# Two halves of 64 tokens on 128x64 array tiles, in place of one product of 128 tokens

## The chip, the cores and the metric

The kernel runs on one core of a Trainium2 chip. The metric is the device time of one execution in microseconds (us), as the median of several runs. TensorE (PE) multiplies; its weight loads (PEld) are recorded apart from its products. VectorE (DVE), ScalarE (ACT) and GpSimd (POOL) do the elementwise work and the gathers, and SyncE (SP) issues most of the transfers.

## The reference, cut to what matters

Two layers work on 1024 tokens (32 sequences of 32) of width 256, all in float32.

```
# layer 0: condition mix, attention, then a mixture of experts with a shared expert
x2     = rmsnorm(x1)
moe    = sum of 4 of 32 experts per token
shared = (silu(x2 @ wsg) * (x2 @ wsu)) @ wsd
x      = x + (resid + moe + shared)
# layer 1: condition mix, then 8 low-rank maps weighted by a softmax
z      = mix(x)                               # 32x32 blocks
h      = relu(z @ W1 + b1)
alpha  = softmax(h @ W2 + b2)                 # 8 weights per token
vx     = einsum('krd,bsd->bskr', V, z)        # 8 x 64 = 512 values per token
out    = einsum('bsk,bskd->bsd', alpha, einsum('kdr,bskr->bskd', U, vx))
x      = x + out
```

## The kernel before, in words

Tokens lie in 8 tiles of 128 (`NT = 8`, `P = 128`), and width 256 in two halves of 128 features (`HC = 2`). Each engine has an instruction stream of its own, written out by hand, and semaphores order the streams against each other. Results of TensorE go to the PSUM tensor `ps`, 8 banks of 512 float32 per partition.

The stages run in this order: the condition mix and first norm; queries, keys and values with rotation; attention scores (`scores`, line 1169) and attention products (`attend`, line 1193), interleaved with the projections (lines 1111, 1145) and with the output projection (`project_o`, line 1213); the second norm, the router (line 1242), the shared expert in two chunks of 512 tokens (`shared_gate_up` line 1252, `shared_out` line 1279); the table of expert tiles; 64 expert tiles (lines 1332 to 1365); and the last stage, layer 1 (lines 1421 to 1467).

`shared_out(c)` takes four tiles of 128 tokens. For each, the stationary operand is 128 hidden features by 128 tokens of `sh`, and the moving operand is `wsd_sb`, 128 by 256.

The last stage works on one token tile `i` at a time, with its steps spread over the engines:

- `mix_tokens(i)` (line 1439): two transposed mixes of the tile into bank 0, once VectorE has added the experts' rows to it (`combine`, line 1022); ScalarE copies them out (`copy_z`, line 645).
- `hidden_product(i)` (line 1449): four products of 128 by 128 columns; ScalarE applies the relu (line 652).
- `vx_product(i)` (line 1467): two products with 512 columns into bank 2 or 3, the stationary operand being 128 features by 128 tokens of `zT`.
- `alpha_product(i)` (line 1458): two products with 8 columns; VectorE and ScalarE make the softmax of them (lines 1031 to 1036 and 657), and VectorE scales `vx` by it (`scale_vx`, line 1042).
- `transpose_vx(i)` (line 1421): four transposes of 128 by 128; ScalarE copies them out in two halves (`copy_vxT`, line 664).
- `low_rank_out(i, half)` (line 1429): two products with 256 columns in each call, four in all, added up in bank 6 or 7; VectorE adds the result to the tile (`finish`, line 1048), and SyncE stores it.

TensorE's order in the loop over `i` from 1 to 6 is: vx of tile `i`, alpha of `i`, low-rank of `i - 1`, mix of `i + 1`, transposes of `i`, hidden of `i + 1`; for `i` = 6 (and for 0) hidden comes ahead of the transposes. For `i` = 0 there is no low-rank product. After the loop come alpha of 7, vx of 7, the first half of low-rank of 6, transposes of 7, and the other three halves of low-rank, of 6 and 7.

Each float32 product of the program is two pairs of weight load and matmul in TensorE's instruction stream, so that the two 512-column products of `vx_product` are the `x4` of line 1467 in a profile, and the four of `low_rank_out` the `x8` of line 1429. The two pairs stand one behind the other in the stream, ahead of those of the next product.

Two places of the kernel before use a part of the array for a product: `scores` has stationary operands of 64 rows and 32 columns, eight positions in all, whose results go to four groups of 32 partitions in each of two banks; `attend` has 32 rows and 128 columns, four positions, each with a bank of its own.

Of the kernel before, what the change touches and what calls it, by code (L numbers as in the profile page):

```python
# [7 lines left out]
B, S, H = 32, 32, 256  # L8
TOK = B * S
P = 128  # L10
NT = TOK // P
BT = P // S
HC = H // P
# [10 lines left out]
KR = NSUB * R  # L24
# [41 lines left out]
def build(nc, x, cond0, cond1, w_cond0, w_cond1, consts, ln1, ln2, wq, wk, wv, wo, gate, bias_e,  # L66
# [6 lines left out]
    with ctx:  # L73
        def sb(name, shape, dt=F32):
            return ctx.enter_context(nc.sbuf_tensor(name, shape, dt))
# [49 lines left out]
        wsd_sb = sb("wsd_sb", [P, H])  # L125
        sh = sb("sh", [P, CW])
# [41 lines left out]
        def late(n):  # L168
            free[0] += n
            assert free[0] <= at  # L170
            return arena[:, free[0] - n:free[0]]
# [9 lines left out]
        zT = late(2 * H).rearrange("p (n c t) -> p n c t", n=2, c=HC)  # L181
# [3 lines left out]
        vxT = late(2 * KR).rearrange("p (n m t) -> p n m t", n=2, m=KR // P)  # L185
# [4 lines left out]
        ut_sb = late(KR // P * H).rearrange("p (m n) -> p m n", n=H)  # L190
        vt_sb = late(HC * KR).rearrange("p (c n) -> p c n", c=HC)
# [9 lines left out]
        ps = ctx.enter_context(nc.psum_tensor("ps", [P, 8, 512], F32))  # L201
# [112 lines left out]
        def slot(job):  # L314
            n = place[job] % 2
            return ps[:, 2 * n:2 * n + 2, :]
# [34 lines left out]
        def load_blocks(eng, m, quarters):  # L351

            rows = mixd[m].rearrange("(i q) (c d) -> q c i d", q=BT, c=S)
            for q in quarters:
                eng.dma_start(wbd[S * q:S * q + S, m, :, S * q:S * q + S], rows[q]).then_inc(wbd_ready[m], 16)
# [3 lines left out]
        @block.sync  # L359
        def _(sp):  # L360
            sp.dma_start(subj[:, 0:1], cond0).then_inc(ld_subj, 16)
            sp.dma_start(subj[:, 1:2], cond1).then_inc(ld_subj, 16)
            sp.dma_start(x_first, x.rearrange("(i b) c t -> (b c) i t", b=BT)).then_inc(ld_x, 16)
            sp.dma_start(cst[:], consts).then_inc(ld_first, 16)
            sp.dma_start(ln1_sb[:], ln1).then_inc(ld_first, 16)

            sp.wait_ge(wbd_zeroed, 1)
            sp.wait_ge(mix_stored[0], 16)
            load_blocks(sp, 0, range(BT // 2, BT))
            sp.dma_start(wk_sb[:], wk).then_inc(ld_qkv, 16)  # L370
            sp.wait_ge(wbd_ready[0], 16 * BT)
            sp.dma_start(wq_sb[:], wq).then_inc(ld_qkv, 16)
            sp.dma_start(wv_sb[:], wv).then_inc(ld_qkv, 16)
            sp.dma_start(wo_sb[:], wo).then_inc(ld_wo, 16)
            for dst, src in ((gate_sb[:], gate), (bias_sb[:], bias_e.broadcast_to([P, E])),
                             (ln2_sb[:], ln2.broadcast_to([P, H])), (wsg_sb[:], wsg), (wsu_sb[:], wsu), (wsd_sb[:], wsd)):
                sp.dma_start(dst, src).then_inc(ld_router, 16)

            def load_experts(e0, e1):
                for m, w in enumerate((weg, weu)):  # L380
                    sp.dma_start(wgu_sb[:, e0:e1, :, m, :], w[:, e0:e1]).then_inc(ld_moe, 16)


            sp.wait_ge(scores_filled, len(units))
            load_experts(E_LATE, E)

            sp.wait_ge(pv_filled, 2 * len(units))
            sp.dma_start(wed_sb, wed).then_inc(ld_moe, 16)
            x_rows = xd.rearrange("(i p) t -> p i t", p=P)
            sp.wait_ge(x2s_ready, 2)  # L390
            sp.dma_start(x_rows[:, 0:CT, :], xs[:, 0:CT, :]).then_inc(xn_stored, 16)

            sp.wait_ge(*freed_by["wo", 1, 1])
            load_experts(0, E_LATE)
            sp.wait_ge(x2s_ready, 4)
            sp.dma_start(x_rows[:, CT:NT, :], xs[:, CT:NT, :]).then_inc(xn_stored, 16)
            sp.dma_start(x_again, x.rearrange("(i b) c t -> (b c) i t", b=BT)).then_inc(ld_again, 16)
            for dst, src in ((ut_sb, u_t), (vt_sb, v_t), (w1_sb, w1), (b1_sb, b1), (w2_sb, w2),
                             (b2_sb, b2.broadcast_to([P, NSUB]))):
                sp.dma_start(dst, src).then_inc(ld_l1, 16)  # L400


            def store_y(n, k):
                sp.wait_ge(y_copied, n + 1)
                sp.dma_start(yd[bass.ds(n * P, P), :], ye[:, k, :]).then_inc(y_stored[k], 16)

            with sp.Fori(0, MOE_TILES // XB) as g:
                for k in range(XB):
                    store_y(g * XB + k, k)

            o_t = out.rearrange("(i b) c t -> i (b c) t", b=BT)
            for i in range(NT):
                sp.wait_ge(final_ready, i + 1)
                sp.dma_start(o_t[i], h_sb[:, i, :]).then_inc(stored, 16)
            sp.wait_ge(stored, 16 * NT)
# [646 lines left out]

        @block.tensor
        def _(pe):
            def claim(job):

                n = place[job]
                if n >= 2:
                    pe.wait_ge(*freed_by[jobs[n - 2]])
# [12 lines left out]
            for c in range(NC):  # L1082
                for half in range(2):
                    claim(("cond", c, half))
                    y = slot(("cond", c, half))[:, 0, :].rearrange("p (i t) -> p i t", t=H)
                    for n, i in enumerate(half_tiles(c, half)):
                        last = nc.tensor.matmul(y[:, n, :], wbd[:, 0, i, :], x_first[:, i, :], start=True, stop=True)
                    last.then_inc(ring_filled, 1)
            keep_warm(WARM_FIRST_NORM)

            def transpose_first(c):
                if c == 0:
                    claim(("xT", 0))
                    pe.wait_ge(ld_first, 32)
                pe.wait_ge(x1s_ready, c + 1)
                for i in range(CT):
                    for hc in range(HC):
                        last = nc.tensor.transpose(first_out(c)[:, hc, i * P:(i + 1) * P],
                                                   xs[:, c * CT + i, hc * P:(hc + 1) * P], ident)
                last.then_inc(ring_filled if c == 0 else xT_filled, 1)  # L1100
# [173 lines left out]
            def shared_out(c):  # L1274
                claim(("shared_y", c))
                pe.wait_ge(*freed_by["shared_gu", c])
                y = slot(("shared_y", c)).rearrange("p b (i t) -> p (b i) t", t=H)
                for i in range(CT):
                    last = nc.tensor.matmul(y[:, i, :], sh[:, i * P:(i + 1) * P], wsd_sb[:], start=True, stop=True)
                last.then_inc(ring_filled, 1)  # L1280

            transpose_first(0)
# [19 lines left out]
            for _ in router(1):  # L1302
                pass
            shared_out(0)
            ranks(1)
            shared_gate_up(1)
# [3 lines left out]
            for c in range(NC):  # L1310
# [3 lines left out]
                for i in range(c * CT, (c + 1) * CT):  # L1314
                    for k in range(K):
                        last = nc.tensor.matmul(slot(("table", 0))[:, 0, 0:M], at_lane[:, i, k, :], at_tile[:, i, k, :],
                                                start=(i == 0 and k == 0), stop=(i == NT - 1 and k == K - 1))
            last.then_inc(sources_filled, 1)
            pe.wait_ge(experts_ready, 1)
            nc.tensor.transpose(slot(("table", 0))[0:1, 1, 0:M], col[0:M, 1:2], ident[0:M, 0:M]).then_inc(ring_filled, 1)  # L1320
            shared_out(1)


# [100 lines left out]
            def low_rank_out(i, half):  # L1424
                pe.wait_ge(vxT_ready, 2 * i + half + 1)
                if i >= 2 and half == 0:
                    pe.wait_ge(final_ready, i - 1)
                for m in (2 * half, 2 * half + 1):
                    last = nc.tensor.matmul(ps[:, 6 + i % 2, 0:H], vxT[:, i % 2, m, :], ut_sb[:, m, :],  # L1429
                                            start=(m == 0), stop=(m == KR // P - 1))  # L1430
                if half:
                    last.then_inc(o_filled, 1)

# [28 lines left out]
            def vx_product(i):  # L1462
                pe.wait_ge(z_copied, i + 1)
                if i >= 2:
                    pe.wait_ge(vx_ready, i - 1)
                for dc in range(HC):
                    last = nc.tensor.matmul(ps[:, 2 + i % 2, :], zT[:, i % 2, dc, :], vt_sb[:, dc, :],  # L1467
                                            start=(dc == 0), stop=(dc == HC - 1))
                last.then_inc(vx_filled, 1)

            mix_tokens(0)
# [66 lines left out]
```

## Time and profile before

| | before |
|---|---|
| runs | 402.59, 400.1, 400.7 us; median 400.7 us |
| the profiled execution | 401.5 us, its span 399.7 us |
| TensorE busy | 373.2 us (93%) |
| VectorE busy | 214.2 us (54%) |
| GpSimd busy | 170.3 us (43%) |
| ScalarE busy | 117.8 us (29%) |
| line 1467 (vx), 32 matmul instructions | 15.1 us busy |
| line 1429 (low-rank), 64 matmul instructions | 15.6 us busy |
| line 1279 (shared expert's last), 16 matmul instructions | 7.0 us busy |

"Busy" is the union of an engine's instructions over the span from the first to the last instruction; the execution's own time is 1.8 us longer than its span. A matmul's recorded duration contains the time it takes through the array, so that back-to-back matmuls overlap in the records, and the step from one start to the next says what one costs.

### The profile page before, as it was taken

The numbers are of one execution on the slowest core, as the hardware profiler recorded it, in microseconds if no ns is written. First come the engines' busy times: TensorE is split into PE (matmuls) and PEld (weight loads), VectorE is DVE, ScalarE is ACT, GpSimd is POOL, SyncE is SP. The second block draws the span as 40 slices with busy tenths as digits, with TensorE's granted clock in tenths as the row PEclk, the third lists the DMA queues.
The fourth block names the chain that finished last, engine by engine and source line by source line (L and its number), as shares of the span: only waits on it lengthen the run. The fifth ranks groups of instructions, "written<-read, shape, count | busy, mean of one in ns | idle before, by whom it ended". The sixth has DMA issues, their size and how long they took to land.

```text
span 399.7 us, 7397 instructions
## 1 busy us (share of the span) xinstructions
PE 373.2 (93%) x2344; PEld 255.3 (64%) x2345; DVE 214.2 (54%) x580; ACT 117.8 (29%) x335; POOL 170.3 (43%) x154
## 2 busy tenths in 40 slices
PE   8889999999999999999852999999999999889997
PEld 3444454544547888887522688878888765467774
DVE  2367347977766231235899244666544432365652
ACT  0321100123062422011100255555555553132322
POOL 2006534957670000000396755555555520777600
PEclk9999999999999999999867699999999999999999
DMA  5791000000004905600993345566558993334400
GB/s 164 239 364 28 1 2 0 2 2 1 2 2 119 293 14 210 264 0 0 287 314 111 94 144 159 150 161 159 160 150 138 133 135 102 105 111 126 132 29 28
DMA packets 24424, 46.28 MB, mean 116 GB/s; under 512 B 6224, under 2 KB 19024, under 8 KB 22992
## 3 DMA queue, kind: packets, MB, share of 16 engines
q1 hardware_dynamic: 17968, 32.65, 24.3%
q0 software_dynamic: 4704, 12.85, 15.9%
q10 hardware_dynamic: 1728, 0.46, 0.6%
q8 instruction: 15, 0.25, 0.3%
q14 instruction: 9, 0.07, 0.1%
HBM read 35.20 MB, written 10.75 MB: 115 GB/s over the span
## 4 chain that ended last, share of the span: by engine, by line
PE 76%; DMA 9%; DVE 9%; issue 2%; POOL 2%; ACT 1%; SPq 0%; DVEq 0%; POOLq 0%; ACTq 0%
PE ps L1111 16%; PE ps L1213 14%; PE ps L1351 14%; PE ps L1365 6%; PE ps L1332 4%; PE ps L1145 3%; PE ps L1429 3%; PE ps L1467 3%; DMA arena<-normed_tokens,src_i 3%; DMA arena<-wv 2%; PE ps L1193 2%; PE ps L1169 2%; PE ps L1358 2%; POOL arena L484 2%; PE ps L1449 2%
## 5 line engine op out<-in xcount | busy, mean ns | idle before, releaser
L473 POOL DMA_INDIRECT arena<-normed_tokens,src_i x64 | 60.4, 944 | 48.3 <-PE ps L1332 42.9
L1111 PE MATMUL ps<-xT,arena 128*128 128x512 f32 x160 | 70.9, 597 | 0.8 <-DMA arena<-wv 0.8
L447 POOL TENSOR_TENSOR arena<-arena 128x1024 f32<-128x1024 f32 x20 | 47.1, 2357 | 56.4 <-DVEq L740 56.3
L1351 PE MATMUL ps<-arena 128*128 x256 | 68.8, 392 | 0.0
L1213 PE MATMUL ps<-arena 128*128 128x256 f32 x256 | 58.6, 384 | 0.0
L1111 PEld LDWEIGHTS ps<-xT,arena 128*128 128x128 f32 x160 | 29.7, 190 | 36.8 <-issue 34.5
L1213 PEld LDWEIGHTS ps<-arena 128*128 128x128 f32 x256 | 47.5, 190 | 6.7 <-issue 0.2
L462 POOL TENSOR_SCALAR arena<-iota,lane_f,cst 128x128 f16<-128x128 f16 x20 | 18.3, 923 | 76.5 <-DVE lane_f L844 76.5
L1351 PEld LDWEIGHTS ps<-arena 128*128 128x128 f32 x256 | 44.6, 194 | 5.6
L971 DVE SCALAR_TENSOR_TENSOR arena<-arena,ps 128x128 f32<-128x128 f32 x64 | 18.4, 288 | 51.8 <-ACT arena L604 51.8
L484 POOL DMA_INDIRECT arena<-expert_out,slot_i x32 | 30.5, 954 | 23.8 <-DMA expert_out<-arena 14.3
L1365 PE MATMUL ps<-arena 128*128 x128 | 38.6, 385 | 0.0
L734 DVE TENSOR_TENSOR arena<-ps,cst 128x1024 f32<-128x1024 f32 x20 | 24.2, 1212 | 24.0 <-PE ps L1111 23.9
L611 ACT ACTIVATE arena<-ps 128x256 f32<-128x256 f32 x64 | 24.6, 385 | 18.1 <-PE ps L1365 18.0
L535 ACT ACTIVATE arena<-ps 128x512 f32<-128x512 f32 x32 | 16.5, 602 | 44.8 <-PE ps L1193 44.8
L597 ACT ACTIVATE arena<-ps 128x256 f32<-128x256 f32 x64 | 24.4, 382 | 15.0 <-PE ps L1332 14.6
L604 ACT ACTIVATE arena<-ps 128x128 f32<-128x128 f32 x64 | 17.8, 278 | 30.2 <-PE ps L1351 30.2
L1332 PE MATMUL ps<-cst,arena 128*128 128x128 f32 x128 | 25.9, 285 | 0.8 <-DMA arena<-normed_tokens,src_i 0.7
L1075 PE MATMUL ps<-warm 128*128 128x512 bf16 x99 | 24.2, 406 | 1.8 <-DVE warm L709 1.2
L736 DVE TENSOR_TENSOR arena<-ps,cst 128x1024 f32<-128x1024 f32 x20 | 24.2, 1212 | 0.0
L1332 PEld LDWEIGHTS ps<-cst,arena 128*128 128x128 f32 x128 | 16.7, 144 | 10.9 <-DMA arena<-normed_tokens,src_i 4.1
L1365 PEld LDWEIGHTS ps<-arena 128*128 128x128 f32 x128 | 19.3, 190 | 5.5 <-issue 0.8
(153 smaller groups left out, 457.2 us busy)
## 6 DMA issues: line engine op xcount, KB each, us to landing
expert_out<-arena SPq DMA_DIRECT2D x64, 128.0 KB, 2.3
arena<-weg SPq DMA_DIRECT2D x2, 2048.0 KB, 9.9
arena<-weu SPq DMA_DIRECT2D x2, 2048.0 KB, 17.0
arena<-wed SPq DMA_DIRECT2D x1, 4096.0 KB, 12.8
arena<-x SPq DMA_DIRECT2D x2, 1024.0 KB, 6.6
arena<-wq SPq DMA_DIRECT2D x1, 2048.0 KB, 8.7
arena<-wo SPq DMA_DIRECT2D x1, 2048.0 KB, 14.1
normed_tokens<-xs SPq DMA_DIRECT2D x2, 512.0 KB, 9.9
```

The costliest lines, as they stand in the source:

```text
L447: nc.gpsimd.tensor_tensor(dst, a, b, ALU.add).then_inc(rope_done, 1)
L473: pool.indirect_dma_start(out=xg[:, n % XB, :], out_offset=None, in_=xd, in_offset=bass.IndirectOffsetOnAxis(ap=src_i[:, n:n + 1], axis=0) ...
L484: pool.indirect_dma_start(out=yg[:, i % 2, k, :], out_offset=None, in_=yd, in_offset=bass.IndirectOffsetOnAxis(ap=slot_i[:, i, k:k + 1], a ...
L597: nc.scalar.activation(xgT[:, k % 2], ps[:, x_bank + k % 2, 0:H].rearrange("p (c t) -> p c t", c=HC), ACT.Copy).then_inc(x_copied, 1)
L611: nc.scalar.activation(ye[:, k, :], ps[:, 6 + k % 2, 0:H], ACT.Copy).then_inc(y_copied, 1)
L734: nc.vector.tensor_tensor(rope_c[:, n % 2].rearrange("p e (b s) -> p e b s", s=S), y, cosT[:, None, None, :].broadcast_to(shape), ALU.mult)
L736: ins = nc.vector.tensor_tensor(rope_s[:, n % 2].rearrange("p e (b s) -> p e b s", s=S), y[:, ::-1], sinT[:, :, None, :].broadcast_to(shap ...
L1111: last = nc.tensor.matmul(slot(job)[:, e, :], w, xT[:, hc, c * CW:(c + 1) * CW], start=(hc == 0), stop=(hc == HC - 1))
L1213: last = nc.tensor.matmul(y[:, n, :], oT[c][:, h, tile * P:(tile + 1) * P], wo_sb[:, h, :], start=(h == 0), stop=(h == HQ - 1))
L1332: last = nc.tensor.transpose(ps[:, x_bank + k % 2, hc * P:(hc + 1) * P], xg[:, k, hc * P:(hc + 1) * P], ident)
L1351: last = nc.tensor.matmul(ps[:, g_bank + k % 2, 0:2 * I], xgT[:, k % 2, hc, :], w, start=(hc == 0), stop=(hc == HC - 1))
L1365: nc.tensor.matmul(ps[:, 6 + k % 2, 0:H], hmT[:, k % 2], w, start=True, stop=True).then_inc(y_filled, 1)
```

## The change

The products of `shared_out`, `low_rank_out` and `vx_product` are issued as two halves of 64 tokens each. A half takes 64 columns of the stationary operand, and its result goes to partitions 0 to 63 or 64 to 127 of the same bank. The moving operand is the same for both, so that each half streams all its 256 or 512 columns. The order is half 0, half 1, then the next product. Nothing changes in the waits, in the semaphores' counts, in the other products or on the other engines. The 8 products of `shared_out`, the 16 of `vx_product` and the 32 of `low_rank_out` become 16, 32 and 64, and their matmul instructions 32, 64 and 128.

```diff
+            HALVES = (slice(0, P // 2), slice(P // 2, P))
...
                 for i in range(CT):
-                    last = nc.tensor.matmul(y[:, i, :], sh[:, i * P:(i + 1) * P], wsd_sb[:], start=True, stop=True)
+                    for half in HALVES:
+                        last = nc.tensor.matmul(y[half, i, :], sh[:, i * P + half.start:i * P + half.stop], wsd_sb[:],
+                                                start=True, stop=True)
...
                 for m in (2 * half, 2 * half + 1):
-                    last = nc.tensor.matmul(ps[:, 6 + i % 2, 0:H], vxT[:, i % 2, m, :], ut_sb[:, m, :],
-                                            start=(m == 0), stop=(m == KR // P - 1))
+                    for t in HALVES:
+                        last = nc.tensor.matmul(ps[t, 6 + i % 2, 0:H], vxT[:, i % 2, m, t], ut_sb[:, m, :],
+                                                start=(m == 0), stop=(m == KR // P - 1))
...
                 for dc in range(HC):
-                    last = nc.tensor.matmul(ps[:, 2 + i % 2, :], zT[:, i % 2, dc, :], vt_sb[:, dc, :],
-                                            start=(dc == 0), stop=(dc == HC - 1))
+                    for half in HALVES:
+                        last = nc.tensor.matmul(ps[half, 2 + i % 2, :], zT[:, i % 2, dc, half], vt_sb[:, dc, :],
+                                                start=(dc == 0), stop=(dc == HC - 1))
```

## Rows read from the trace of the kernel before

**Rows 1.** The page: granted clock by slice (tenths), chain by engine.

```profile
PEclk9999999999999999999867699999999999999999
PE 76%; DMA 9%; DVE 9%; issue 2%; POOL 2%; ACT 1%; SPq 0%; DVEq 0%; POOLq 0%; ACTq 0%
```

**Rows 2.** Chain of waits, one tile of the last stage: start us, us, what.

```profile
361.68 0.34 PE ps L1458 x4
362.02 1.83 PE ps L1429 x8
363.85 0.44 PE ps L1439 x4
364.29 0.63 PE ps L1421 x4
364.92 1.00 PE ps L1449 x8
365.93 1.72 PE ps L1467 x4
```

**Rows 3.** Busy time by stretch, one tile of the last stage.

```profile
379.00:385.00 6.00, 6.00 (x33) 4.56 (x32) 3.82 (x11) 1.98 (x7) 0.00 (x0) 1.00 0.16 46
```

**Rows 4.** Timeline around the first scores: start us, us, engine, line, operation.

```profile
55.90 0.59 PE L1161 MATMUL ps<-arena 128*128 128x512 bf16 x2
56.42 2.03 PE L1169 MATMUL ps<-arena 64*32 64x128 f32 x128
58.38 1.12 PE L1111 MATMUL ps<-xT,arena 128*128 128x512 f32 x2
```

**Rows 5.** Timeline, 56.42 to 56.55 us alone: matmuls of the scores.

```profile
56.42 0.34 PE L1169 MATMUL ps<-arena 64*32 64x128 f32 x8
```

**Rows 6.** Weight loads by line and shape: busy us, mean ns, idle before.

```profile
L1169 PEld LDWEIGHTS ps<-arena 64*32 64x32 f32 x512 | 7.0, 105 | 1.7 <-issue 1.7
L1429 PEld LDWEIGHTS ps<-arena 128*128 128x128 f32 x64 | 11.6, 190 | 1.7 <-issue 0.5
```

**Rows 7.** Timeline, 128.50 to 128.86 us: from full array to 32x128 tiles.

```profile
128.32 0.59 PE L1213 MATMUL ps<-arena 128*128 128x256 f32 x2
128.84 0.39 PE L1193 MATMUL ps<-arena 32*128 32x128 f32 x3
```

**Rows 8.** Chain of waits, output projection around one group of attention products.

```profile
124.40 4.51 PE ps L1213 x20
128.91 1.10 PE ps L1193 x32
130.01 6.03 PE ps L1213 x27
```

**Rows 9.** Timeline, last stage, from mix to transposes.

```profile
363.52 0.69 DVE L1042 TENSOR_TENSOR arena<-ps,arena 128x512 f32<-128x512 f32 x1
363.69 0.61 PE L1439 MATMUL ps<-wbd,h_sb 128*128 128x128 f32 x4
...
364.27 0.66 PE L1421 MATMUL ps<-cst,arena 128*128 128x128 f32 x4
364.33 0.39 ACT L645 ACTIVATE arena<-ps 128x256 f32<-128x256 f32 x1 [1.31 <-PE ps L1439]
```

**Rows 10.** Timeline of TensorE, the same two steps two tiles later.

```profile
375.63 0.61 PE L1439 MATMUL ps<-wbd,h_sb 128*128 128x128 f32 x4
376.38 0.66 PE L1421 MATMUL ps<-cst,arena 128*128 128x128 f32 x4
```

**Rows 11.** Timeline, the last tiles: transposes of tile 7 and what follows.

```profile
393.86 0.42 PEld L1421 LDWEIGHTS ps<-cst,arena 128*128 128x128 f32 x4 [0.38 <-DVE arena L1042]
...
394.35 2.76 PE L1429 MATMUL ps<-arena 128*128 128x256 f32 x12
```

**Rows 12.** Timeline: TensorE's next work behind each of the two `shared_out`.

```profile
203.61 0.19 PE L1265 MATMUL ps<-chosen,tri 128*128 128x32 bf16 x1 [4.11 <-DVE chosen L817]
...
223.07 0.69 PE L1332 MATMUL ps<-cst,arena 128*128 128x128 f32 x2 [0.16 <-DMA arena<-normed_tokens,src_i]
```

## The prediction

> **What bounds the kernel now.** I read the page first: the table above has TensorE busy for 93% of the span, the chain that ended last gives it 76%, and its granted clock is full everywhere but around the router and the expert table [rows 1]. Then the chain of waits from 345 us on, for the last stage, where two of the three edits lie. A tile takes 5.97 us there, from one vx product to the next, and the chain runs from TensorE to TensorE without a step on another engine: 0.34 (alpha), 1.83 (low-rank), 0.44 (mix), 0.63 (transposes), 1.00 (hidden), 1.72 (vx) [rows 2]. The windows agree, with 6.00 of 6.00 us busy [rows 3]. What the change adds to TensorE's stream here therefore adds to the time, apart from what falls into the small waits priced below.
>
> The step from one matmul to the next is a matter of the moving columns: 1.72 us for four instructions with 512 columns is 0.43 each [rows 2], so 0.215 for 256 and 0.108 for 128. Low-rank's eight take 8 x 0.215 = 1.72 of their 1.83; the other 0.1 is its first weight load, which can't be fetched early behind alpha's short products.
>
> **The products themselves: no gain, no loss.** A half still streams every moving column, so there is as much to stream twice. The halves cost nothing only if both run at once in their parts of the array. The scores show such parts at work: 128 instructions of 128 columns on 64x32 tiles would be 13.8 us one behind the other, and with the two row groups alone 6.9 us, but they take 1.96 us from their first start to the start of the next full product [rows 4]. That is near 128 / 8 x 0.108 = 1.73 us, so the four column groups do run at once, though each streams for itself. Within the first 0.13 us eight of them start [rows 5], although the two instructions of a product stand one behind the other in the stream and the second must wait for its tile: a tile whose second instruction waits doesn't hold up the other tiles. For two tiles of 64 columns I take the same: 1.72 us for vx and for low-rank, as before. A gain would need a step below 0.215 us for 256 columns, and even the tiled scores don't go below 0.108 for 128. Products: +0 us.
>
> **The change of tiling: this costs.** Each tiled group now stands between full-array products. What a change of array shape costs shows at the attention products. The last full product before them starts at 128.32 + 0.215, so it is through at 128.75; the first tiled one starts at 128.84, so 0.09 us pass [rows 7]. In the other direction, 32 tiled instructions on 4 tiles need 8 x 0.108 = 0.86, the step is 1.10 [rows 8], and the remaining 0.24 are again 0.09, plus a first weight load in the open. That load has a price of its own: a load of 128 columns takes 190 ns, of 32 columns 105 ns [rows 6], so 0.89 ns a column, 0.11 us for 128 and 0.06 for 64. The next 20 full products take 4.51 us against 20 x 0.215 = 4.30 [rows 8]: 0.11 for their first load and 0.09 for the next change. So going in costs 0.09 + 0.06 = 0.15 us, coming out 0.09 + 0.11 = 0.20, and a group 0.35.
>
> The bounds of that price: above, the whole cost of a tiled group in the trace. Scores: from the end of the products before (55.90 + 2 x 0.215 = 56.33) to 58.38 plus 0.11 is 2.16 us [rows 4], less 1.73, so 0.43; the attention products give 0.09 + 0.24 + 0.11 = 0.44. Both have more tiles, that start one after the other. Below, nothing: the trace has no change in columns alone, with all 128 rows kept. I take 0.35, since both directions and both shapes show it. The Trainium skill (TensorEngine Tiling (Array Packing), Key Properties) says that a change of the tiling mode, other than of the tile, drains the engine; it gives no price. Rows 7 agree with 0.09 us.
>
> **What one tile pays.** Tiles 1 to 6 have two groups each, vx and low-rank.
> - Into vx, behind hidden, whose records leave no gap: +0.15.
> - Out of vx, through alpha, into low-rank: now 0.36 and 0.1 of open load, 0.45 in all; then 0.09 + 4 loads of 0.11 + 0.15 = 0.68. +0.23.
> - Out of low-rank into mix: +0.20.
>
> That is 0.58 us a tile, or 3.5 for six. What can swallow some of it? Behind mix the transposes wait for VectorE's scaling: mix ends at 363.69 + 0.44 = 364.13, the transposes start at 364.27 [rows 9]. The scaling hangs on alpha, and low-rank with its two changes now lies behind alpha, so this wait closes. But the time isn't saved: hidden of the next tile needs mix by way of ScalarE, whose copy ends at 364.33 + 0.39 = 364.72 [rows 9], and hidden starts at once behind it, 0.64 after mix. That wait is late next, so the transposes' gain is taken back. Only tile 4, where mix ends at 376.07 and the transposes start 0.31 later [rows 10], gives back 0.16 (its hidden starts 0.80 behind mix instead of 0.64), and tile 1 0.04. 3.5 - 0.2 = 3.3.
>
> Tile 0's vx lies ahead of TensorE's wait for the gathered rows of tile 1: +0. At the end: into vx of tile 7, where an open load of 0.08 stood already, +0.06; low-rank of 6 follows it in the same shape; out of it into the transposes of 7, +0, since these wait for VectorE anyhow and their load is open now [rows 11]; into the last three low-rank halves, +0.15; and nothing follows these. Last stage: 3.3 + 0.2 = 3.5 us.
>
> **The shared expert's product.** Behind the first of the two, TensorE sits idle for 4.11 us until VectorE has chosen the experts, and behind the second 0.16 us until a gather lands [rows 12]. Going in, the second stands behind a wait for VectorE; coming out it pays 0.09, or 0.18 at the half clock of this stretch, against the 0.16; the load of the transposes behind it is open already. +0 us. If the gather came first, up to 0.2.
>
> Nothing is added to another queue, and no wait is new. Sum: 3.5 us on the profiled execution's own 401.5 gives 405.0; on the median of 400.7 it gives **404.2 us**, +0.9%.
>
> **The rivals.**
> - *Changing columns alone costs nothing, or half.* For it: no row shows such a change; 128 rows stay in use. Against it: 0.09 us both ways and at both shapes. It gives 400.7 to 402.4. Chance 0.15.
> - *The second half waits for the first.* For it: both halves read all 128 rows, and no row shows two 128-row tiles at once. The place is TensorE's stream in the last stage: 32 instructions of 0.43 and 64 of 0.215 come on top, 13.8 + 13.8 us, and 3.3 behind the expert table, where 0.16 is all the cover: about 433 us. It decides from the first product on; were 1 half in 50 held up, the loss would already be over 1%. Against it: four column groups ran at once in the scores. Chance 0.06.
> - *The loads no longer hide.* In tiles that share their rows, each load of 64 columns could wait for the tile's running product. 12 rounds a tile (4 of vx, 8 of low-rank) at 0.06 us are 0.7, 5.6 over eight tiles, less 0.9 for the 15 first loads counted already: +4.7, 408.9 us. The scores reload each tile between products and still keep to 1.96 us [rows 4], and the full-array loads of this stage hide too, 4.56 us of them beside 6.00 of products [rows 3]. Chance 0.07. The Trainium skill (TensorE: Matmul & The Clock Gate, The mechanism, in the part on packing small matmuls) has loads overlap running matmuls only where row groups differ, which speaks against this change; the full-array rows just named contradict it.
> - *A gain.* It would need tiled products faster than full ones, or waits that close without another behind them. No row shows the first, and [rows 9] speak against the second. Were low-rank's open load of 0.1 and the wait of 0.14 behind mix to go in all of seven tiles, and the changes free, it would be 1.7 us: 399.0 us. Chance 0.03, and 0.02 for over 1%.
>
> **How the numbers follow.** My forecast has the remaining 0.69, with 403.3 to 405.6: the upper end is 0.44 in place of 0.35 a group for 14 groups, the lower a quarter less. The range takes in the first rival and some disorder above: 400.4 to 406.6, leaving out the second to fourth rival, 0.16. A measurement of this kernel can tell about 1% from no change, so slower by over 1% begins at 404.7: a third of the forecast's cases (0.23), and the second and third rival (0.13), make 0.36. Faster by over 1%: 0.02. Within 1%: 0.62.
>
> **What would show it.** The chain in the last stage still goes from TensorE to TensorE, with a tile period near 6.5 us. Line 1467 has x8 a tile and line 1429 x16, at 1.72 us each between changes; were the halves not at once, they'd show 3.4. Gaps of about 0.09 stand ahead of and behind each. A period of 5.97 would mean a free change of shape; 7.1 and more, open loads. The transposes' wait for VectorE is gone, and hidden still starts 0.64 behind mix. What would make me wrong: a drain for columns alone of another size, or tiles whose queues hold each other up although the scores' don't.

## The result and the profile after

The changed kernel takes 404.8 us (median of 404.51, 404.8 and 406.07), 4.1 us more than the 400.7 of before: a ratio of 1.0085, with a 95% interval of 1.0046 to 1.0124. The forecast was 404.2 us in a range of 400.4 to 406.6. The profiled execution took 404.8 us, its span 403.0 us, against 401.5 and 399.7. The page of the changed kernel, busy times and granted clock:

```profile
PE 375.5 (93%) x2456; PEld 249.3 (62%) x2457; DVE 214.7 (53%) x580; ACT 117.4 (29%) x335; POOL 170.1 (42%) x154
...
PEclk9899999999999999999967999999999999999999
```

TensorE has 112 matmul instructions more, as the 56 products that were split should give, and is busy 2.3 us longer over the span. That sum hides two parts. From the transposes ahead of vx of tile 1 to VectorE's last addition it is busy for 46.6 us in place of 42.9, 3.8 us more, and ahead of them for 328.9 in place of 330.3. A gap of 0.09 us doesn't show as idle time, since a matmul's record reaches beyond its last column; the starts show it.

The numbers of the lines have moved: vx is line 1473, alpha 1463, low-rank 1434, mix 1444, transposes 1425, hidden 1454, the shared expert's product 1282. The chain of waits of the changed kernel in the last stage (start us, us, what), to be read against [rows 2]:

```profile
362.55 1.88 PE ps L1434 x16
364.43 0.64 PE ps L1444 x4
365.07 0.60 PE ps L1425 x4
365.67 1.03 PE ps L1454 x8
366.70 1.87 PE ps L1473 x8
368.57 0.54 PE ps L1463 x4
369.11 1.88 PE ps L1434 x16
370.99 0.64 PE ps L1444 x4
371.63 0.44 PE ps L1425 x4
372.06 0.04 issue
372.10 1.16 PE ps L1454 x8
```

From low-rank to low-rank a tile takes 6.56 us, where it took 5.97. The pieces say where the 0.59 lies: vx 1.87 for 1.72, alpha 0.54 for 0.34, low-rank 1.88 for 1.83, mix 0.64 for 0.44. Transposes and hidden together are 1.63 or 1.64, as they were (0.63 + 1.00). The instructions of vx and low-rank are twice as many, and neither takes twice as long.

The timeline of TensorE in the changed kernel shows what stands between the groups:

```profile
367.97 0.60 PE L1473 MATMUL ps<-arena 128*64 128x512 f32 x2
368.50 0.61 PE L1463 MATMUL ps<-arena 128*128 128x8 f32 x4
369.04 1.95 PE L1434 MATMUL ps<-arena 128*64 128x256 f32 x16
370.92 0.71 PE L1444 MATMUL ps<-wbd,h_sb 128*128 128x128 f32 x4
```

The last two matmuls of vx, one of each half, start at 367.97. With 0.43 for 512 columns they have streamed by 368.40, and alpha starts at 368.50, so the change of shape takes about 0.1 us here, where only the columns change and all 128 rows stay in use. Low-rank needs 370.92 - 369.04 = 1.88: 1.72 of streaming, 0.06 for the first load, 0.09 for the way back.

The difference lies in the last stage. From the first matmul of vx of tile 1 to the end of the span it is 403.0 - 353.51 = 49.5 us, and in the kernel before 399.7 - 353.82 = 45.9: 3.6 us more. This stretch starts behind the change into that vx, which it leaves out: vx starts 0.59 us behind the transposes ahead of it (at 352.92), and 0.49 in the kernel before (353.33). Counted from these transposes, the stage is 3.7 us longer.

The stretch is given for every experiment below, since what lies ahead of it varies by more than the cost in question. The first key product, ahead of every edit and behind a load of weights, starts at 25.04 us here and at 23.83 before. This kernel had made that up by the last stage, and the granted clock is part of it: from 220 to 225 us and from 225 to 230 it is 0.66 and 1.00 of the full 2.4 GHz here, and 0.50 and 0.74 before (0.50 is the lower level, 1.2 GHz). In both kernels TensorE had waited 3.9 us for VectorE shortly ahead, until 218.4 and 217.2 us.

### The profile page after: what moved, and what is told of

It reads as the page before. It is cut to its first block, busy times and chain, and to the rows that moved or that the text cites. A ratio compares the mean times of both kernels' runs of the same rounds, so it can differ in the third digit from the quotient of the medians.

```text
span 403.0 us, 7621 instructions
## 1 busy us (share of the span) xinstructions
PE 375.5 (93%) x2456; PEld 249.3 (62%) x2457; DVE 214.7 (53%) x580; ACT 117.4 (29%) x335; POOL 170.1 (42%) x154
## 4 chain that ended last, share of the span: by engine, by line
PE 79%; DVE 8%; DMA 7%; issue 3%; POOL 2%; ACT 1%; SPq 0%; DVEq 0%; POOLq 0%; ACTq 0%
PE ps L1113 16%; PE ps L1215 14%; PE ps L1355 13%; PE ps L1369 6%; PE ps L1434 4%; PE ps L1336 3%; PE ps L1147 3%; PE ps L1473 3%; DMA arena<-normed_tokens,src_i 2%; PE ps L1195 2%; PE ps L1171 2%; PE ps L1454 2%; POOL arena L484 2%; PE ps L1362 2%; DMA arena<-w_cond,subj 2%
## 5 line engine op out<-in xcount | busy, mean ns | idle before, releaser
L1355 PE MATMUL ps<-arena 128*128 x256 | 67.7, 387 | 0.0
L1215 PEld LDWEIGHTS ps<-arena 128*128 128x128 f32 x256 | 47.5, 190 | 6.7 <-issue 0.2
L1355 PEld LDWEIGHTS ps<-arena 128*128 128x128 f32 x256 | 43.6, 190 | 5.4
L1369 PE MATMUL ps<-arena 128*128 x128 | 38.5, 384 | 0.0
L1022 DVE SCALAR_TENSOR_TENSOR h_sb<-arena,w,h_sb 128x256 f32<-128x256 f32 x32 | 15.5, 486 | 13.3 <-DMA arena<-expert_out,slot_i 12.7
```

The source lines that it names most:

```text
L1215: last = nc.tensor.matmul(y[:, n, :], oT[c][:, h, tile * P:(tile + 1) * P], wo_sb[:, h, :], start=(h == 0), stop=(h == HQ - 1))
L1355: last = nc.tensor.matmul(ps[:, g_bank + k % 2, 0:2 * I], xgT[:, k % 2, hc, :], w, start=(hc == 0), stop=(hc == HC - 1))
L1369: nc.tensor.matmul(ps[:, 6 + k % 2, 0:H], hmT[:, k % 2], w, start=True, stop=True).then_inc(y_filled, 1)
```

## The experiments

Each kernel was run beside the kernel before on the same chip. "Stretch" is the span less the start of vx of tile 1, rounded at the end; "period" is a tile's, from one vx to the next, over the five steps from tile 1 to tile 6 (the order changes behind it).

| kernel | ratio to before, 95% interval | stretch, us | period, us |
|---|---|---|---|
| before | | 399.7 - 353.82 = 45.9 | 5.97, once 6.03 |
| changed | 1.0085 (1.0046 to 1.0124) | 403.0 - 353.51 = 49.5 | 6.56 |
| shared expert alone | 1.0027 (0.9999 to 1.0055) | 401.5 - 355.61 = 45.9 | 5.97, once 6.04 |
| vx alone | 1.0044 (1.0016 to 1.0071) | 403.8 - 355.95 = 47.8 | 6.31 |
| low-rank alone | 1.0038 (1.0012 to 1.0063) | 402.8 - 355.24 = 47.5 | 6.21 |
| alpha too | 1.0022 (0.9996 to 1.0048) | 402.2 - 355.78 = 46.4 | 6.10 |
| all but the transposes | 0.9985 (0.996 to 1.001) | 400.2 - 355.29 = 44.9 | 5.83, twice 5.89 |
| half by half | 1.0102 (1.005 to 1.0154) | 405.0 - 355.16 = 49.8 | 6.62 |
| that stage alone | 0.9993 (0.9964 to 1.0021) | 400.8 - 355.55 = 45.3 | 5.83 to 5.92, the first 6.22 |
| router too | 0.9991 (0.9964 to 1.0019) | 398.5 - 353.43 = 45.1 | 5.84 to 6.01 |
| half of vx | 1.0032 (0.9971 to 1.0094) | 401.6 - 353.57 = 48.0 | 6.32 |
| eight, then eight | 1.0286 (1.0232 to 1.034) | 411.6 - 356.58 = 55.0 | 7.48 |

My theory was the one of the prediction: each change of the array's shape costs a drain and an uncovered first load, and the tiled products themselves nothing. The rival was a cost of each tiled product.

**One edit at a time.** Shared expert alone:

```diff
 # the changed kernel, with vx and low-rank as before
-                    for half in HALVES:
-                        last = nc.tensor.matmul(ps[half, 2 + i % 2, :], zT[:, i % 2, dc, half], vt_sb[:, dc, :], ...)
+                    last = nc.tensor.matmul(ps[:, 2 + i % 2, :], zT[:, i % 2, dc, :], vt_sb[:, dc, :], ...)
-                    for t in HALVES:
-                        last = nc.tensor.matmul(ps[t, 6 + i % 2, 0:H], vxT[:, i % 2, m, t], ut_sb[:, m, :], ...)
+                    last = nc.tensor.matmul(ps[:, 6 + i % 2, 0:H], vxT[:, i % 2, m, :], ut_sb[:, m, :], ...)
```

> The shared expert's product alone in halves; the last stage as before. Theory of the changes of array shape (each costs 0.09 us of drain plus a first weight load in the open, where nothing covers it): both groups stand ahead of a wait, so +0.0 us (-0.3 to +0.3 with the measurement). Rival, each tiled product costs something of its own (3.5 us over 56 products that were split, 0.06 each): 8 products, +0.5 us.

The stretch is that of the kernel before, to 0.1 us. The ratio doesn't exclude no change, nor a cost of half a per cent, and its middle, +1.1 us, is outside what I had stated and above the rival's +0.5; the time alone settles nothing. In the changed kernel's timeline TensorE waits behind both places, as it did in [rows 12]:

```profile
204.82 0.19 PE L1267 MATMUL ps<-chosen,tri 128*128 128x32 bf16 x1 [5.30 <-DVE chosen L817]
...
224.31 0.44 PE L1336 MATMUL ps<-cst,arena 128*128 128x128 f32 x2 [0.52 <-DMA arena<-normed_tokens,src_i]
```

5.30 and 0.52 us are left, and 4.19 and 0.27 in the trace of the shared expert alone, so these products don't hold up TensorE's next work. They don't take longer either: the second group is busy for 3.68 us in that trace and for 3.75 in the kernel before, both at a granted clock of 0.50. The whole time goes with the clock: of the kernel before's 35 runs beside this one, 18 have a mean granted clock of 0.978 or more, and they have a median near 400.9 us; of this kernel's ten runs only three do. No run shows that the edit lowers the clock: the changed kernel has it too, with 0.979 in two of three runs, and vx alone, without it, has 0.978 or more in only four of twelve.

Vx alone, the changed kernel with the shared expert and low-rank as before:

> Only vx in halves; low-rank and the shared expert as before. Theory of the changes of shape: per tile 0.15 going in, then 0.09 and four loads of 0.11 in place of 0.36 for alpha, so +0.32 and a tile period of 6.29 us in place of 5.97; over the stage +2.1 us. Rival, a cost per tiled product (0.06 each): 16 products, +1.0 us, and the period +0.12.

Low-rank alone, with the shared expert and vx as before:

> Only low-rank in halves; vx and the shared expert as before. Theory of the changes of shape: per tile +0.06 going in (its open load of 0.1 was there already) and +0.20 coming out, 6.23 us a tile; +1.6 us in all. Rival, a cost per tiled product (0.06 each): 32 products, +2.0 us, twice that of vx alone; the first theory has it below vx alone.

A tile in the chain of waits, of vx alone:

```profile
362.33 1.87 PE ps L1470 x8
364.20 0.54 PE ps L1460 x4
364.74 1.83 PE ps L1431 x8
366.57 0.44 PE ps L1441 x4
367.01 0.63 PE ps L1423 x4
367.65 1.00 PE ps L1451 x8
```

and of low-rank alone:

```profile
361.62 1.72 PE ps L1470 x4
363.34 0.34 PE ps L1461 x4
363.68 1.88 PE ps L1432 x16
365.56 0.64 PE ps L1442 x4
366.20 0.44 PE ps L1423 x4
366.64 0.04 issue
366.68 1.16 PE ps L1452 x8
```

Vx alone costs 0.15 at vx and 0.20 at alpha behind it, low-rank alone 0.05 at itself and 0.20 at mix behind it. The stretches are longer by 1.9 and 1.6 us; with the change into vx of tile 1 counted (from the transposes ahead of it), it is 2.1 and 1.7, where I had 2.1 and 1.6. These add up to 3.7, as in the changed kernel. Low-rank has twice the products of vx and costs less, which the rival has the other way round.

**The same changes of shape with half the products.** Half of vx is vx alone, with the first of its two products whole:

```diff
-                    for half in HALVES:
+                    for half in (HALVES if dc else (slice(0, P),)):
```

> vx alone, and of its two products only the second in halves, the first whole: 8 products split instead of 16, but as many changes of shape as with both. Theory of the changes of shape: the period of vx alone with both in halves, 6.31 us, and the stretch from vx of tile 1 to the end 47.8 us as there. Rival, a cost per tiled product: half of that loss, 6.14 us and 46.9 us.

```profile
366.37 1.87 PE ps L1470 x6
368.24 0.54 PE ps L1460 x4
```

1.87 and 0.54 again, and a period of 6.32: with 8 products split in place of 16, the cost is the same to 0.01 us a tile. It hangs on the changes of shape and not on the products. (The stretch is 0.2 us longer than that of vx alone: its vx of tile 1 starts with the whole product, so that the change lies inside, and vx of tile 7 takes 1.97 in place of 1.87.)

**More products, fewer changes.** Alpha too is the changed kernel with

```diff
-                    last = nc.tensor.matmul(ps[:, 4, 0:NSUB], hT[:, i % 2, hc, :], w2_sb[:, hc, :], ...)
+                    for t in HALVES:
+                        last = nc.tensor.matmul(ps[t, 4, 0:NSUB], hT[:, i % 2, hc, t], w2_sb[:, hc, :], ...)
```

> The changed kernel with alpha's products in halves too, so that vx, alpha and low-rank of a tile are one tiled group, with two changes of shape a tile in place of four. Theory of the changes of shape: +0.15 and +0.20 a tile remain; between vx and low-rank, eight loads of 64 columns in place of four of 128 are 0.44 if they go one by one and 0.22 if the two tiles' go together. Period 6.35 or 6.15 us in place of 6.55; in all +2.3 or +1.0 us over the kernel before. Rival, a cost per tiled product: 16 more products are split, so 1.0 us more than the changed kernel, +4.5 us.

```profile
365.77 0.64 PE ps L1444 x4
...
368.05 1.87 PE ps L1474 x8
369.91 0.21 PE ps L1464 x8
...
371.84 0.70 DVE arena L1042
...
372.58 0.66 PE ps L1425 x4
```

The sixteen more tiled products make the stage 3.1 us shorter than the changed kernel's (46.4 for 49.5), and the rival is out. Alpha itself falls to 0.18 to 0.21 us with eight loads of 64 columns, from 0.34 with four of 128: loads for the two halves go side by side. The records of the loads show it: those of one half start 0.006 us behind those of the other, and the next pair 0.058 later. That is the better of my two cases, and its +0.5 us over before is below even that case's 1.0. The last two rows are a wait that stays in one tile of this kernel: VectorE's scaling ends at 372.54, and the transposes start behind it.

All but the transposes splits mix and hidden in the same manner:

```diff
-                    last = nc.tensor.matmul(ps[:, 0, hc * P:(hc + 1) * P], h_sb[:, i, hc * P:(hc + 1) * P], wbd[:, 1, i, :], ...)
+                    for t in HALVES:
+                        last = nc.tensor.matmul(ps[t, 0, hc * P:(hc + 1) * P], h_sb[:, i, hc * P + t.start:hc * P + t.stop],
+                                                wbd[:, 1, i, :], ...)
...
-                        last = nc.tensor.matmul(ps[:, 1, hc * P:(hc + 1) * P], w1_sb[:, dc, hc * P:(hc + 1) * P], ...)
+                        for t in HALVES:
+                            last = nc.tensor.matmul(ps[t, 1, hc * P:(hc + 1) * P],
+                                                    w1_sb[:, dc, hc * P + t.start:hc * P + t.stop], ...)
```

> The changed kernel with alpha, mix and hidden in halves too: in the last stage only the transposes still use the full array, so a tile has one change out of the tiled shape ahead of them and one back behind them. Theory of the changes of shape: both lie beside waits (for VectorE's scaling ahead of the transposes, 0.14 us in the kernel before; for ScalarE's copy ahead of hidden), so the period falls to 5.9 to 6.2 us and the total to between -0.5 and +1.5 us against before. Rival, a cost per tiled product: more than the changed kernel, over +5 us.

```profile
363.25 1.77 PE ps L1434 x16
365.02 0.44 PE ps L1445 x8
365.46 0.04 issue
365.50 0.66 PE ps L1425 x4
366.15 1.02 PE ps L1456 x16
367.18 1.72 PE ps L1477 x8
368.89 0.18 PE ps L1467 x8
```

Everything the change had added is gone (1.72 for vx, 0.44 for mix), and alpha and low-rank are shorter than in the kernel before: 0.16 and 0.06. The two changes that are left, around the transposes, cost 0.09 together: from the end of mix to vx it is 0.04 + 0.66 + 1.02 = 1.72 for 1.63. The period is 5.83 us, 0.14 under before's and a little below the 5.9 to 6.2 that I expected, and the stretch 1.0 us shorter. The whole time can't be told from the kernel before's.

**Which of two waiting halves holds up the other.** Half by half is the changed kernel with the two inner loops of vx and low-rank exchanged:

```diff
-                for m in (2 * half, 2 * half + 1):
-                    for t in HALVES:
+                for t in HALVES:
+                    for m in (2 * half, 2 * half + 1):
```

> The changed kernel, but each call issues all products of half 0 and then all of half 1, with the same instructions and the same changes of shape. If a tile's waiting instructions never hold up the other tile: the same time as the changed kernel, +3.5 us over before. If only one instruction can wait at a tile while one runs: the second half starts two steps late, +0.86 us a vx and +0.43 a low-rank, period about 7.85 us, some +12 us over before. If the halves run at once only by the alternation, and not at all otherwise: near twice the product time, +0.86 x 2 a tile and more, over +20 us.

In the other, low-rank of tiles 0 to 5 is one group of eight and eight; `low_rank_out(i, 0)` does nothing there and `low_rank_out(i, 1)` takes all four `m`:

```diff
+                if half == 0 and i < NT - 2:
+                    return
...
+                ms = range(KR // P) if i < NT - 2 else (2 * half, 2 * half + 1)
                 for t in HALVES:
-                    for m in (2 * half, 2 * half + 1):
+                    for m in ms:
```

> As half by half, but low-rank of tiles 0 to 5 waits for both halves of the copied transposes and issues all eight instructions of half 0, then all eight of half 1. With four and four the group took 1.93 us. If as many as seven instructions can wait at a tile without holding up the other: near 1.9 us again and the period 6.6 us. If only three can: the second half starts four steps late, 0.86 us more, period 7.5 us.

The chain of waits of half by half, and then of eight, then eight:

```profile
364.26 1.93 PE ps L1434 x16
...
368.47 1.87 PE ps L1473 x8
```

```profile
371.62 1.87 PE ps L1476 x8
...
374.03 2.79 PE ps L1437 x16
```

And the timeline of TensorE in the first 0.9 us of one low-rank group, in the changed kernel and in eight, then eight:

```profile
369.04 1.08 PE L1434 MATMUL ps<-arena 128*64 128x256 f32 x8
```

```profile
373.96 1.08 PE L1437 MATMUL ps<-arena 128*64 128x256 f32 x4
```

With four instructions of half 0 and then four of half 1, vx is as short as with the halves in turn, and low-rank only 0.05 longer. With eight and then eight, low-rank takes 2.79 us, 0.86 more: four steps of 0.215. In the first four steps one tile works alone, four matmuls in place of eight; the other tile's first load starts at 374.88, with the fifth matmul of the first tile. That fits one instruction running at a tile and three waiting there: the eighth finds room only when the fifth starts, and until then TensorE's stream stands, and the other tile with it. Half by half shows the same in small, and where its 0.05 comes from: the second call's first load of the second tile starts only at 378.35, with the first tile's fifth matmul (378.34), so it can't be fetched early. So four and four fall under the first case of their expectation, but its condition, that waiting instructions never hold up the other tile, is refuted by eight and eight. That run's second case gave a period of 7.5 us; it is 7.48.

**A version that beats both?** That stage alone is all but the transposes, with the shared expert whole. Router too is that, with the router's product of the second chunk in halves:

```diff
+                        for t in (HALVES if c else (slice(0, P),)):
-                        last = nc.tensor.matmul(slot(("logits", c))[:, 0, i * E:(i + 1) * E], xT[:, hc, n * P:(n + 1) * P], ...)
+                            last = nc.tensor.matmul(slot(("logits", c))[t, 0, i * E:(i + 1) * E],
+                                                    xT[:, hc, n * P + t.start:n * P + t.stop], ...)
```

> All of the last stage but the transposes in halves, and the shared expert's product whole again. If the shared expert's halves cost nothing, as its waits say, this is the time of the same kernel with them: the stretch from vx of tile 1 to the end 44.9 us, 1.0 us under the kernel before, and the median about 0.25% under it. If the shared expert's halves cost something, this is faster still, by up to 0.5 us.

> As the run beside it, with the router's product of the second chunk (32 moving columns, bound by its weight loads of 128 columns, 16 instructions at 0.11 us) in halves too. If a gain of the tiled shape is that loads of the two tiles run together, as alpha's do (8 instructions in 0.20 us for 4 in 0.36), these products fall from 1.8 to about 0.85 us, less 0.15 for going in; VectorE waits for them, so -0.6 to -0.8 us against the run beside it. If VectorE or the expert weights' transfer is late there anyhow: the same time as the run beside it.

Timeline of that stage alone, then of router too:

```profile
195.06 1.97 PE L1244 MATMUL ps<-gate_sb,xT 128*128 128x32 f32 x16 [1.11 <-ACT xT L570]
196.87 0.46 PE L1281 MATMUL ps<-wsd_sb,sh 128*128 128x256 f32 x1
...
198.41 0.28 DVE L789 TENSOR_REDUCE rt<-ps 128x4 f32<-128x128 f32 x1
```

```profile
194.75 1.12 PE L1245 MATMUL ps<-gate_sb,xT 128*64 128x32 f32 x32 [1.11 <-ACT xT L570]
195.80 0.48 PE L1283 MATMUL ps<-wsd_sb,sh 128*128 128x256 f32 x1
...
197.36 0.81 DVE L854 TENSOR_SCALAR arena<-iota,lane_f,cst 128x128 f16<-128x128 f16 x3
198.09 0.28 DVE L789 TENSOR_REDUCE rt<-ps 128x4 f32<-128x128 f32 x1
```

The router's products fall from 1.81 to 1.05 us, way in and out included, and nobody gains: VectorE makes the tables of the first chunk (line 854) before it takes the logits (line 789). It takes them at 198.41 us in the one and at 198.09 in the other, 1.5 and 2.3 us after the products are done. The second case of the expectation holds, and the ratios of the two kernels are the same, 0.9993 and 0.9991. Neither can be told from the kernel before. The shared expert's halves again show no cost: without them the time isn't better than with them (0.9985). That stage alone has a stretch of 45.3 us and not the 44.9 expected. 0.33 of the 0.4 is its first period, 6.22 for 5.89, and the chain shows a late gather there: expert rows land at 357.04 after 4.17 us, where the gathers in the other kernels' chains take 2.7 or 2.8. VectorE adds these rows ahead of tile 1's softmax, from 1.59 us behind the start of vx on, in place of 0.92. So its scaling comes late, and the transposes of tile 1 wait for it.

## Why the prediction was right

- *The products cost nothing in two halves.* Right. Vx streams for 1.72 us in either form and low-rank too, and in all but the transposes the chain shows 1.72 with no change of shape around it. The conclusion from the scores, with their four column groups, held for two groups of 64.
- *A change of shape costs 0.09 us, and the first load behind it is open.* Right, and for a change in columns alone too, which no row of before had. That the size would carry over was taken from other shapes, and no row could have said so. With it the first rival (changing columns alone is free, chance 0.15) falls, with the gap of 0.1 us ahead of alpha. The upper bound of 0.44 a group isn't reached either: two tiles start side by side.
- *One tile pays 0.58 us.* Measured 0.59: +0.15 into vx (forecast 0.15), +0.25 out of vx and into low-rank (0.23), +0.20 into mix (0.20).
- *The closed wait ahead of the transposes is taken back by ScalarE's copy.* Right: transposes and hidden together keep their 1.63 us, in the changed kernel as in both single edits.
- *Tiles 4 and 1 give back 0.16 and 0.04 us.* Too much. Tile 4 gives back 0.06 (its period was 6.03, and all are 6.56 now) and tile 1 nothing. In tile 4 of the kernel before hidden started 0.16 later behind mix, as the prediction says, but its first load had been fetched by then (the load at 376.76, the matmul at 376.87), so that hidden took 0.89 to the next vx and not 0.99. The prediction counted the delay and not the load that it hid.
- *Last stage 3.5 us.* Measured 3.7 with the change into tile 1's vx counted: tiles 1 to 6 pay 3.5 (forecast 3.3; most of the difference is what tiles 4 and 1 didn't give back) and the end 0.2 (0.2). Vx alone pays 2.1, low-rank alone 1.7.
- *The shared expert's product: nothing.* The waits behind it bear that out, and its busy time; the ratio of the kernel that has it alone leaves half a per cent open.
- *Second half waits for the first; loads no longer hide; a gain.* The first two would show as 3.4 us for vx, or as a period of 7.1 and more. Neither does. (The terms named for the first of them add up to 431.6 us without the changes of shape and 435.1 with them, where the prediction says 433; nothing hangs on it.) The second half can be made to wait: four instructions of one half in a row don't do it, eight do. The rule of the Trainium skill (TensorE: Matmul & The Clock Gate, The mechanism) by which loads overlap only with products on other row groups doesn't describe this kernel: low-rank's sixteen loads use all rows, and its products keep their step of 0.215 us. The same section also lets a load go ahead when it goes to the background weight buffer; that fits, and no run here shows which buffer a load goes to. A gain exists, in a form I hadn't priced: loads of the two halves go side by side, which makes alpha 0.16 us shorter once it needs no change of shape of its own.
- *The total.* 404.2 us was forecast and 404.8 measured. Of the 0.6 between them, 0.2 is the stage; the rest lies ahead of it, where both kernels vary: vx of tile 1 starts between 353.51 and 355.95 us in the changed kernel and the three with one edit, whose work up to there is the same but for the shared expert's product. Two causes of that spread are in the traces, when the first weights land (the first key product starts between 23.83 and 25.48 us in these and the kernel before) and how long the clock stays at its lower level around the expert table. The runs show the second: the 79 runs of the kernel before beside the experiments have a median of 400.9 us where the mean granted clock is 0.978 or more (38 runs), and of 403.2 where it is less. The two runs of the changed kernel at 0.979 took 404.51 and 404.80 us, 3.7 above the mean of those 38 of the kernel before, which is the stage's 3.7. So the cost is right. That the median came within 0.6 us of the forecast is partly luck: the kernel before's own median is 400.7 in the three runs that the forecast starts from, and 401.3 to 402.3 in the four sets beside the experiments.

## What to carry to other kernels

Count changes of the array's shape, not tiled products: each costs TensorE about 0.09 us and leaves the next weight load open, 0.06 us for 64 columns and 0.11 for 128, unless TensorE waits there anyway. Splitting a full product by columns gains nothing while its loads are hidden. It shortens TensorE's work only where loads are the bound (few moving columns), and then for a whole run of products between two changes; no kernel here became faster by it as a whole, beyond the noise. Before pricing a wait that closes, look for the next one behind it: here the transposes' wait vanished and ScalarE's copy held the time.

## What was not expected of the hardware

- Weight loads for two column tiles go side by side: alpha's eight loads of 64 columns and their products took 0.18 to 0.21 us, where four of 128 took 0.34, and the router's thirty-two took 1.05 us where sixteen of 128 took 1.81.
- Three instructions can wait at a column tile while one runs there, as far as these two orders show, without holding up the other tile: four of one half in a row cost 0.05 us in low-rank, eight cost 0.86 more.
